# A four-block layer stack in batches: the finished batch's sums and statistics stand ahead of the first scan, the attention's statistics in two steps without a scan

### What is the reference?

```python
def _layernorm(x, axis=-1, eps=1e-05): ...        # (x - mean) / sqrt(var + eps)

# L0 attention, per token row: Q = unit rows of an affine layernorm, K = unit rows of k_weight
s = jnp.clip(jnp.einsum('nh,ih->ni', Q, K), -1.0 + 1e-06, 1.0 - 1e-06)
B = jnp.power(1.0 - jnp.arccos(s) / jnp.pi, 9)
X = _l2_normalize(jnp.einsum('ni,ih->nh', B, q_weight)) + bias
# L0 ffn: all 8 experts, gates of the top 2
h = jax.nn.relu(jnp.einsum('th,ehf->etf', xf, W1) + b1[:, None, :])
y = jnp.einsum('etf,efh->eth', h, W2) + b2[:, None, :]
out = jnp.einsum('te,eth->th', gate, y)
# L1 attention: a selective scan over 1024 tokens, 256 channels x 16 states
def step(h, inp):
    dt_t, Bs_t, x_t = inp
    h = h * jnp.exp(-A_exp[None] * dt_t[..., None]) + Bs_t[:, None, :]
    return (h, jnp.sum(h, axis=-1) + D * x_t)
y = ys.transpose(1, 0, 2) * jax.nn.silu(z)
return y @ W_out
# L1 ffn: top-1 router with capacity; dispatch, two layers with gelu, combine
expert_inputs = jnp.einsum('bnd,bnec->becd', token_inputs, dispatch)
h = jax.nn.gelu(jnp.einsum('becd,edh->bech', expert_inputs, W1))
expert_outputs = jnp.einsum('bech,ehd->becd', h, W2)
output = jnp.einsum('becd,bnec->bnd', expert_outputs, combine)

# x is 8 x 1024 x 128, f32
x = _layernorm(x + _L0_attn_ref(x, ...), axis=-1)
x = _layernorm(x + _L0_ffn_ref(x, ...), axis=-1)
x = _layernorm(x + _L1_attn_ref(x, ...), axis=-1)
x = _layernorm(x + _L1_ffn_ref(x, ...), axis=-1)
return x
```

### What was edited?

`summed_early` is true of batches 0 to 4. For these, steps 1, 3 and 5 of `d_out` (eight sums of a gathered tile, scaled by its gate, and the residual; then the tiles' statistics) leave the loop and stand in a new part `d_sum` on VectorE, between `b_logits` and the first of the scans ahead, one turn part earlier. Step 9 (`minus_mean`) stays in the loop. The attention's statistics, in the loop of two tiles each in steps 7, 8, 9 and 10, become four tiles each in steps 7 and 9. No other engine's program is changed.

```diff
--- before.py
+++ after.py
@@ -281,6 +281,10 @@
         def d_at(d, n):
 
             return 4 if len(d) == 1 else 10 * n
+
+        def summed_early(d):
+
+            return d + 3 < NB and d <= LAST_LATE
 
         def d_norm_at(d, n):
 
@@ -443,6 +447,8 @@
                     part("c_bs", c1, 1)
                 if has_a:
                     part("b_logits", a)
+                if beside:
+                    part("d_sum", late)
                 if has_c1:
                     part("scan_ahead", c1, range(0, LEAD // 2))
                 if has_d and not inline:
@@ -1078,9 +1084,9 @@
 
             def a_norm(a, n):
 
-                if n < 4:
+                if n in (0, 2):
                     dve.wait_ge(sems["x_loaded"], raised("x_loaded", a, 16))
-                    norm_in(S1, X, "A", a, range(2 * n, 2 * n + 2))
+                    norm_in(S1, X, "A", a, range(2 * n, 2 * n + 4))
                 elif n == 5:
                     minus_mean(S1, "A", a)
                 elif n == 16:
@@ -1104,7 +1110,7 @@
                             v.tensor_tensor(out=HG[:, j % 3, :], in0=HR[:, j % 2, :], in1=PS[:, GATE, :],
                                             op=ALU.mult).then_inc(sems["hg_done"], 1)
                         for n, d1 in enumerate(d):
-                            if 0 <= j - d_at(d, n) < 10:
+                            if 0 <= j - d_at(d, n) < 10 and (j - d_at(d, n) == 9 or not summed_early(d1)):
                                 d_out(d1, j - d_at(d, n))
                         if a is not None and j >= A_AT:
                             a_norm(a, j - A_AT)
@@ -1136,6 +1142,9 @@
                     dve.wait_ge(sems["yC_done"], raised("yC_done", b, 1))
                     norm_in(S2, Y2, "C", b)
                     assert count.pop("vC") == per["vC"]
+                elif what == "d_sum":
+                    for n in (1, 3, 5):
+                        d_out(b, n)
                 elif what == "x3_now":
                     norm_out(S2, x3(b), Y2, "C", b, 1, "x3_done")
                 elif what == "b_out" and c == 0:
```

### What does the profiler show before the change?

One profiled execution on the slowest core, in us unless ns is written; L12 is line 12 of the kernel. 1 busy time (PEld: TensorE's weight loads), 2 busy tenths in 40 slices (PEclk: granted clock), 3 DMA queues, 4 the chain that ended last, 5 costly groups with the idle time before them and its releaser, 6 DMA issues.

```text
span 1666.3 us, 16085 instructions
## 1 busy us (share of the span) xinstructions
PE 1277.2 (77%) x5036; PEld 668.3 (40%) x5036; DVE 1303.2 (78%) x2428; ACT 1016.5 (61%) x1360; POOL 777.7 (47%) x476
## 2 busy tenths in 40 slices
PE   3289589858988888898888888888888886865633
PEld 1233343335325622482247423652257224641223
DVE  2533869996998799979998899979997996339821
ACT  3525766685667757686668666775767562464312
POOL 2001036823683458626663659165844573343311
PEclk9679779987999889997999799979998897877756
DMA  8000000001000100010000100010001000100001
GB/s 211 13 0 1 0 13 1 0 1 38 0 1 1 49 2 26 1 39 12 26 1 21 30 0 26 1 50 1 26 1 36 3 26 0 50 26 13 13 25 38
DMA packets 53334, 34.13 MB, mean 20 GB/s; under 512 B 7145, under 2 KB 50072, under 8 KB 53248
## 3 DMA queue, kind: packets, MB, share of 16 engines
q1 hardware_dynamic: 49152, 25.05, 5.3%
q0 software_dynamic: 4096, 8.05, 1.7%
HBM read 20.32 MB, written 13.11 MB: 20 GB/s over the span
## 4 chain that ended last, share of the span: by engine, by line
PE 38%; issue 26%; DVE 24%; ACT 6%; POOL 3%; DMA 1%; DVEq 0%; SPq 0%; POOLq 0%; ACTq 0%
PE PS L1323 7%; DVE wide L1034 5%; PE PS L1344 5%; PE PS L1468 3%; PE PS L1513 3%; PE PS L1500 3%; DVE bst L943 3%; PE PS L1391 3%; PE PS L1314 3%; DVE hidden L1104 2%; DVE wide L1163 2%; PE PS L1571 2%; PE PS L1353 2%; PE PS L1558 2%; PE PS L1519 1%
## 5 line engine op out<-in xcount | busy, mean ns | idle before, releaser
L1034 DVE TENSOR_TENSOR_SCAN wide<-wide,PS 128x1024 f32<-128x1024 f32 x256 | 583.8, 2280 | 46.6 <-PE PS L1353 39.0
L587 POOL TENSOR_TENSOR XS<-XS,wide 128x1024 f32<-128x1024 f32 x242 | 483.1, 1996 | 229.8 <-DVE clear_of L1045 222.2
L1323 PE MATMUL PS<-XT,w1b_s 128*128 128x512 f32 x512 | 311.1, 693 | 10.9 <-ACT hidden L766 10.9
L724 ACT ACTIVATE wide<-DT,nega 128x1024 f32<-128x1024 f32 x256 | 290.6, 1140 | 31.8 <-DVE wide L1034 29.2
L1344 PE MATMUL PS<-hidden,w2b_s 128*128 128x512 f32 x512 | 271.2, 612 | 10.1 <-DVE hidden L1104 9.8
L766 ACT ACTIVATE hidden<-PS,b_s 128x512 f32<-128x512 f32 x256 | 174.3, 682 | 156.7 <-DVE hidden L1104 91.3
L1104 DVE TENSOR_TENSOR hidden<-hidden,PS 128x512 f32<-128x512 f32 x256 | 168.2, 665 | 46.0 <-PE PS L1331 43.9
L1344 PEld LDWEIGHTS PS<-hidden,w2b_s 128*128 128x128 f32 x512 | 95.6, 193 | 132.6 <-issue 109.5
L1353 PE MATMUL PS<-bs3T,sel_bs 48*128 48x512 bf16 x512 | 109.8, 432 | 49.2 <-DVE wide L1034 47.3
L1323 PEld LDWEIGHTS PS<-XT,w1b_s 128*128 128x128 f32 x512 | 85.5, 203 | 88.2 <-issue 72.9
L629 POOL TENSOR_TENSOR DT<-DT,hidden 128x1024 f32<-128x1024 f32 x16 | 37.5, 2342 | 175.0 <-DVE bs L1254 155.7
(11 more groups left out here) (197 smaller groups left out, 2171.7 us busy)
## 6 DMA issues: line engine op xcount, KB each, us to landing
X<-_attn_hidden_states_dram SPq DMA_DIRECT2D x8, 512.0 KB, 4.1
XD<-slot_x SPq DMA_DIRECT2D x8, 512.0 KB, 4.9
slot_y<-Y SPq DMA_DIRECT2D x8, 512.0 KB, 3.2
out_dram<-Y SPq DMA_DIRECT2D x7, 512.0 KB, 3.5
w1d_s<-in_L_ffn_W_dram SPq DMA_DIRECT2D x1, 2048.0 KB
w2d_s<-in_L_ffn_W_dram SPq DMA_DIRECT2D x8, 256.0 KB
w1b_s<-in_L_ffn_W_dram SPq DMA_DIRECT2D x1, 1024.0 KB
w2b_s<-in_L_ffn_W_dram SPq DMA_DIRECT2D x8, 128.0 KB
```

Of the source, the lines that this page charges most:

```text
L587: g.tensor_tensor(out=YX[:, d, :], in0=YX[:, d, :], in1=HS[:, k % N_H, :], op=ALU.add)\
L724: s.activation(dA[:, k % N_A, :], DT[:, d, :], ACT.Exp, scale=nega[:, d, n_:n_ + 1])\
L1034: v.tensor_tensor_scan(HS[:, k % N_H, :], dA[:, k % N_A, :], flat(PS[:, bank:bank + 2, :]), 0.0, ALU.mult, ALU.add)\
L1323: m.matmul(PS[:, Z0 + j % 2, :], w1b_s[:, e, f * P:(f + 1) * P], XT1[:, h * CH:(h + 1) * CH], start=True, stop=True).then_inc(sems["z_ps_d ...
```

### What were the times without the change?

| what | value |
| --- | --- |
| time, median of 3 runs | 1665.66 us (1662.32 to 1666.2) |
| the profiled execution's own time | 1668.04 us |
| span in the profile | 1666.3 us |
| VectorE (DVE) busy | 1303.2 us, 78% |
| TensorE (PE) busy | 1277.2 us, 77% |
| ScalarE (ACT) busy | 1016.5 us, 61% |
| GpSimd (POOL) busy | 777.7 us, 47% |
| mean granted TensorE clock | 0.867 of full |
| shares of the chain that ended last | PE 38%, issue 26%, DVE 24%, ACT 6%, POOL 3% |

### Did it help?

About level: a run takes 0.28% more time than it did.

The changed kernel takes 1665.95 us in the median of 20 runs (1662.79 to 1671.44), the kernel before 1661.85 us in 20 runs (1659.66 to 1667.45): ratio 1.0028, 95% interval 1.0017 to 1.004, so slower by 0.3%. The executions of both kernels fall on a few separate values (before near 1660.5 and 1665.5 us, after near 1662.8, 1665.8 and 1671.1). The profiled execution of before took 1668.04 us, longer than all 20 of its runs, that of after 1665.84 us, at its median. The pair of traces can thus show where the forecast gain went, but not the last 4 us.

A forecast was written before the change was run, and what follows sets the result against it. It took VectorE to set the pace in the loop, TensorE at full clock: 7.1 us saved less 1.6 us overrun in the gap, 5.5 us times five batches, 27.5 us, giving 1638 us, range 1629 to 1648.

The forecast's parts named there:

- the forecast gain: Whole kernel: 27.5 us less, to 1638 us, from 5.5 us in each of five batches; faster 0.94.
- Work taken out of the loop shortens it nearly one for one, 7.1 us a batch: Mixed loop: finished batch's sums (2.51 and 2.50 us) and statistics (2.23), less overlap, leave VectorE's path: 7.1 us a batch.
- VectorE sets the pace through the loop with TensorE at full clock: Mixed loop of the batch shown: VectorE steps from scan to multiply without idle time, granted TensorE clock full.
- The moved work overruns the idle time ahead of the first scan by 1.6 us, because GpSimd's addition blocks the sums: Gap's end: 6.9 us of blocking, sums and statistics against 5.33 us of VectorE idle time, overrun 1.6 us.
- 2.35 + 2.2 = 4.55: Gap's end: 2.35 us blocked by GpSimd's addition, then 2.2 us for the eight sums.
- Net 5.5 us a turn, 27.5 us in all: Loop saving 7.1 us less gap overrun 1.6 gives 5.5 us a batch, times five batches 27.5 us.
- The attention's statistics in two steps move equal work, about 1 us: Attention's statistics taken in two steps: equal work, may cover a few short TensorE waits, about 1 us in all.
- The strongest way to the other side is a late gather, 1672 us: Gap: sums wait for late gathers, first scan some 8 us later each batch, 1672 us; slower 0.03.

### Why was the prediction wrong?

The main cause: the move of the sums saved what it was to save, and TensorE's clock took it back. At the start of the loop TensorE stands at half its clock in both kernels. Before, it came up 1.5 to 5.0 us after the loop's first multiply; in the changed kernel about 14 us after it, in six of eight loops. For as long as it is down TensorE sets the pace: VectorE waited 3.33 and 1.38 us for it, and the loop's first four steps took 16.4 us and not 11.5. With six extra products that keep TensorE at work in the wait ahead of the loop, the changed kernel took 1632.63 us and the kernel before 1658.15: the same change, 25.5 us faster by the medians and at least 18.2 us in any pair of their executions, where without them it took 1665.95 against 1661.85.

Point by point:

- "Work taken out of the loop shortens it nearly one for one, 7.1 us a batch": right where the work was. In one turn (loop and gap of one batch), steps 4 to 10 of the loop went from 18.37 to 13.35 us and steps 10 to 20 from 29.88 to 28.80, 6.1 us; with the clock held up in both kernels 18.38 to 12.36 and 29.88 to 28.80, 7.1 us. The finished batch's sums and statistics, for which the 7.1 us were reckoned, make 6.4 of them: with these alone moved and the clock up early, steps 4 to 10 took 12.00 us and steps 10 to 20 29.90. The other 0.7 us came with the attention's statistics. The step of the prediction that failed is the ground given for it, that VectorE sets the pace through the loop with TensorE at full clock. That is true from about step 2 on in the turn from whose trace it was read. It was taken as fixed for the whole loop, while the start of the loop depends on when the clock comes up, and the change shifts that start.
- "The moved work overruns the idle time ahead of the first scan by 1.6 us, because GpSimd's addition blocks the sums": right in kind, 1.15 us measured. The eight sums took 4.28 us and not 2.35 + 2.2 = 4.55; the one that ran beside GpSimd's 2.38 us addition took 2435 ns against a median of 342 ns. The Trainium skill, GPSIMD Engine Reference, section 1 (Specifications), says that GpSimd shares its SBUF interfaces with VectorE and contends there with VectorE instructions that have two SBUF inputs; the trace agrees for these sums, which read two.
- "Net 5.5 us a turn, 27.5 us in all": the net of loop and gap holds about with the clock up, 4.7 us in one turn (176.1 to 171.4 us), 5.1 us a turn in the mean of the four whole turns from the fourth loop to the last, and 25.5 us in the whole kernel by the medians. Without the extra products the turn took 177.5 us before and 177.4 us after.
- "The attention's statistics in two steps move equal work, about 1 us": alone they took 1664.22 us beside 1662.46, which is no difference that the runs can tell (0.9992 to 1.0032). Beside the moved sums they gave the 0.7 us a loop just named.
- "The strongest way to the other side is a late gather, 1672 us": the sums waited for no gather there. The way that came true, TensorE's clock, was not among those named, though the trace of before showed the lower clock at the loop's start.

Why the clock came up so late is shown in part. It is no property of the new order of work: with the same order and 1.6 us of added work late in the loop, no loop had the long stretch (steps 0 to 4 over 16 us) and the kernel took 1647.93 us, 18 us less with some 11 us more to do; with 0.8 us added, two loops had it and the time was 1654.92; with the attention's statistics put back to four steps, two loops had it and the time was 1648.07.

What it goes with is the moment at which the loop starts, and the traces say which. In all eight traces every change of the granted clock falls on one regular grid in time, the same through the whole execution, to within 0.1% of the distance between its points. Ten loops have the long stretch: six in the changed kernel, two with 0.8 us added, two with the attention's statistics put back. Their first multiply starts between 0.85 of that distance behind a point of the grid and 0.01 behind the next point. The 32 other loops of the six kernels without the extra products (before, after, each part of the change alone, and the two with added work), each kernel's first loop left out, start between 0.04 and 0.82, and none has the long stretch. (In a first loop there is no scan, and the two that start at 0.93 and 0.96 do not have it.) The changed kernel stays at the bad place turn after turn: its turns from the third loop on are 177.2 to 177.5 us long, which moves the start by less than 0.1 of the distance each time, from 0.99 in the third loop to 0.85 in the last. The long stretch itself is part of that length. The kernel before stays in the same way at a good place, 0.55 in each of its last four loops. This rests on the place of each loop in the traces; no run set the place by itself. The Trainium skill, TensorE: Matmul & The Clock Gate, section "What's actually happening", says that the throttled state is the default, that activity lifts it, and that the monitor runs freely beside the kernel; by its freely running monitor, a shift in time alone changes when the clock comes up. The traces agree in kind, with 1.5 to 5.0 us after the first multiply in the 32 loops and 13.6 to 14.2 us in the ten.

Left open: why the changed kernel is 4 us slower than before, rather than equal to it, since the trace of before is of an execution of 1668.04 us, longer than that of after; and why, at that place of the grid, the clock stays down for 16 us under unbroken work.

### What carries over to other kernels?

When work is moved between a stage that VectorE bounds and the wait ahead of it, ask what TensorE's clock does at the border: look at the granted clock in short windows there and at the duration of one product, and price the first steps at both clocks. A gain that a timing shows as missing can be real and hidden; a few products that nobody reads, in the wait ahead of the loop, tell the two apart in one pair of runs, and here they made the fastest kernel as well (1632.63 us). Small changes of a kernel with such a border should also be compared with the clock held up: without it the comparison above measured the moment and not the change.

### What did the runs show of the hardware?

TensorE was busy for 15.00 of 15.00 us at a granted clock of 0.50 (762 to 777 us in the changed kernel); in the same kernel with 1.6 us more work late in each loop the clock was up after some 5 us. That extra work made the kernel faster by 18 us (1665.95 to 1647.93). A VectorE sum that took 0.34 us alone took 2.44 us beside a 2.38 us addition on GpSimd.

The Trainium skill, TensorE: Matmul & The Clock Gate, section "What's actually happening", puts the cost of the clock's ramp at under 1% of a typical kernel's span. Here holding the clock up at the start of the loops was worth 3.7 us in the kernel before (1661.85 to 1658.15, 0.2%), but 33 us in the changed one (1665.95 to 1632.63, 2.0%): the first agrees, the second does not, and the measurement decides.
